# Expert layers on one core: the next unit's layer one issued ahead of this unit's layer two

## The chip, the core and the metric

The kernel runs on one core of a Trainium2 chip. A core has a matrix engine (TensorE, PE in the rows), three engines for elementwise work (VectorE or DVE, ScalarE or ACT, GpSimd or POOL) and a sync engine (SyncE, SP) that issues transfers. Each engine takes its instructions in order from its own queue, and they are kept in step by semaphores only: an instruction waits until a named counter has reached a value. TensorE reads SBUF and writes PSUM, a small memory of eight banks per partition, and another engine must read ("evict") the result before the bank is written again. The metric is the device time of one execution in microseconds, the median of several.

## The reference, cut to what matters

The kernel computes a small network on 4 x 1101 tokens of 64 features: a tokenizer, an mLSTM layer, a layer of eight dense experts, a Mamba layer and a layer with routed tokens, each behind a layernorm. The change concerns the experts alone:

```python
w = jax.nn.softmax(feat @ Wr + br, axis=-1)            # one weight per token position and expert
h = jnp.einsum('bfd,edh->bfeh', x, W1) + b1
h = jax.nn.relu(_bn(h, g1, be1, m1, v1))               # layer one
h = jnp.einsum('bfeh,ehk->bfek', h, W2) + b2
h = jax.nn.relu(_bn(h, g2, be2, m2, v2))               # layer two
y = jnp.einsum('bfeh,ehd->bfed', h, Wo) + bo           # layer three
return jnp.einsum('bfed,fe->bfd', y, w)                # weighted sum over the experts
```

## The kernel before

Two batches share the 128 partitions (64 features each), and the two pairs lie side by side, so that one tile of 128 x 736 holds both pairs for 368 token positions. There are NG = 3 such groups of positions and E = 8 experts: 24 **units** n, group n // 8, expert n % 8. Each of the five network layers is a stage that begins when the layernorm before it has ended; the experts' stage begins when the expert weights and the layernorm output are there and the router's weights are transposed, and ends when the sum of the last group has been added to the hidden state, on which the next layernorm works.

For one unit, with the names of the code:

- `layer1(n)` on TensorE: four matmuls (`both_pairs`, line 574) of 64 x 64 weights by 368 columns, one in each quarter of the array, into PSUM banks 2 and 3. In the trace each of these f32 matmuls is two records, so a layer is 8 records.
- `hidden1(n)` on ScalarE (L895, a helper line that all its activations share): batch norm and ReLU of banks 2 and 3 into one of two buffers `h1b`; it counts up `h1_ev`.
- `layer2(n)` on TensorE: the same matmuls on `h1b`, into banks 4 and 5. It waits for `h1_ev` and for `h2_ev` of the unit before, that is until banks 4 and 5 have been read.
- `hidden2(n)` on ScalarE: the same for banks 4 and 5 into `h2b`; it counts up `h2_ev`.
- `spread_weight(n)` on TensorE: one bf16 matmul (L592) that spreads the router's weight of the expert over the partitions, into bank 6 or 7 by turns.
- On VectorE one multiplication (L1488) of `h2b` by that weight into `hwb`; it counts up `hw_ready`.
- `layer3(n)` on TensorE: four matmuls on `hwb`, summed over the eight experts of a group in banks 0 and 1. With the eighth expert two bias matmuls (L604, four records) close the sum, VectorE adds it to the hidden state (L1493, L1495; it counts up `ffn_out`), and the next group's first `layer3` waits for that.

The order on each engine is the order in which this is written out. Line numbers are those of the kernel before.

Of the kernel before, what the change touches and what calls it, by code (L numbers as in the profile page):

```python
# [76 lines left out]
def build(nc, x, txt, wdft, wts, wexp, bn, out, dbg=None):  # L77
    lay, nw = places(WEIGHTS)
    elay, ne = places(EXPERTS)
    with ExitStack() as ctx:  # L80
# [5 lines left out]
        def s(name):  # L86

            if name not in sems:
                sems[name] = ctx.enter_context(nc.semaphore(name))
            return sems[name]  # L90
# [4 lines left out]
        def w(name):  # L95
            a, n = lay[name]
            return W_[:, a:a + n]
# [57 lines left out]
        def ew(name, e):  # L155
            a = elay[name][0] + e * 128
            return EW[:, a:a + 128]

        def twin(a, i):

            return a.rearrange("p a t -> p (a t)")[:, i * NPAIR * G:(i + 1) * NPAIR * G].rearrange("p (a t) -> p a t", a=NPAIR)
# [98 lines left out]
        def cols(k):  # L260
            return slice(k * G, (k + 1) * G)
# [22 lines left out]
        def seq_of(e):  # L284

            return e * 128, min(128, SP - e * 128)
# [50 lines left out]
        def ln_act(act, n, xc, sq, rs):  # L337
            for g in range(NGR + 1):
                if g < NGR:
                    ln_square(act, n, g, xc, sq)  # L340
                if g >= 1:
                    ln_log(act, n, g - 1, rs)
            ln_root(act, n, range(NGR), rs)
# [60 lines left out]
        def _(pe):  # L404
# [113 lines left out]
            for u in range(NPAIR * NT):  # L518
                n = seq_of(u % NT)[1]
# [48 lines left out]
            NX = NG * E  # L568

            def both_pairs(bank, weight, data, start, stop):  # L570

                for p in range(NPAIR):
                    for b2 in range(2):
                        last = nc.tensor.matmul(PS[half((b2 + p) % 2), bank + p, 0:G], weight[half(b2), 64 * b2:64 * b2 + 64],  # L574
                                                data[half(b2), p, :], start=start, stop=stop, skip_group_check=True)
                return last

            def layer1(n):
                if n >= 1:
                    pe.wait_ge(s("h1_ev"), n)  # L580
                both_pairs(2, ew("E1", n % E), P1[:, :, cols(n // E)], True, True).then_inc(s("l1_ps"), 1)

            def layer2(n):
                pe.wait_ge(s("h1_ev"), n + 1)
                if n >= 1:
                    pe.wait_ge(s("h2_ev"), n)
                both_pairs(4, ew("E2", n % E), twin(h1b, n % 2), True, True).then_inc(s("l2_ps"), 1)

            def spread_weight(n):
                if n >= 2:  # L590
                    pe.wait_ge(s("hw_ready"), n - 1)
                nc.tensor.matmul(PS[:, 6 + n % 2, 0:G], pick8[:, (n % E) * 128:(n % E + 1) * 128], wTb[:, cols(n // E)],  # L592
                                 start=True, stop=True).then_inc(s("spread_w"), 1)

            def layer3(n):
                k, e = n // E, n % E
                pe.wait_ge(s("hw_ready"), n + 1)
                if e == 0 and k >= 1:
                    pe.wait_ge(s("ffn_out"), k)
                last = both_pairs(0, ew("E3", e), twin(hwb, n % 2), e == 0, False)  # L600
                if e == E - 1:
                    pe.wait_ge(s("bias_weights"), 1)
                    for p in range(NPAIR):
                        last = nc.tensor.matmul(PS[:, p, 0:G], w("ebias"), wT[:, cols(k)], start=False, stop=True,  # L604
                                                skip_group_check=True)
                last.then_inc(s("l3_ps"), 1)

            layer1(0)
            spread_weight(0)
            for n in range(NX):  # L610
                layer2(n)
                if n + 1 < NX:
                    layer1(n + 1)
                    spread_weight(n + 1)
                if n >= 1:
                    layer3(n - 1)
# [254 lines left out]
            for b in range(B):  # L871
# [3 lines left out]
                for j in range(NT):  # L875
                    x_ = b * NT + j
                    n = 128 if j < NT - 1 else LAST
# [13 lines left out]
        def _(act):  # L891
            step = stepper(act, "act_step")

            def f(o, i, fn, **kw):
                return nc.scalar.activation(o, i, fn, **kw)  # L895
# [86 lines left out]
            for u in range(NPAIR * NT + 1):  # L982
                if u < NPAIR * NT:
                    n = seq_of(u % NT)[1]
# [43 lines left out]
            def hidden1(n):  # L1028
                act.wait_ge(s("l1_ps"), n + 1)
                if n >= 2:  # L1030
                    act.wait_ge(s("l2_ps"), n - 1)
                e = n % E
                f(twin(h1b, n % 2), PS[:, 2:4, 0:G], ACT.Relu, bias=bnb[:, 0, e:e + 1],
                  scale=bns[:, 0, e:e + 1]).then_inc(s("h1_ev"), 1)

            def hidden2(n):
                act.wait_ge(s("l2_ps"), n + 1)
                if n >= 2:
                    act.wait_ge(s("hw_ready"), n - 1)
                e = n % E  # L1040
                f(twin(h2b, n % 2), PS[:, 4:6, 0:G], ACT.Relu, bias=bnb[:, 1, e:e + 1],
                  scale=bns[:, 1, e:e + 1]).then_inc(s("h2_ev"), 1)

            hidden1(0)
            for n in range(NG * E):
                hidden2(n)
                if n + 1 < NG * E:
                    hidden1(n + 1)
            f(aneg[:, :], w("A_log"), ACT.Exp).then_inc(s("a_exp"), 1)
            ln_act(act, 3, P1, P2, P3)  # L1050

# [720 lines left out]
```

## Time and profile before

| | |
|---|---|
| median of 3 runs | 1097.47 us (1096.16 to 1099.6) |
| the profiled execution's own time | 1096.09 us |
| its span, first to last instruction | 1094.1 us |
| experts' stage, first matmul to the last addition | 358.8 to 435.7 us |
| granted TensorE clock, mean over the span | 0.729 of full speed |

The profile is of one execution. A row of the timeline gives start, duration, engine, line, operation, tiles and the count of instructions that were merged; in brackets stands how long the engine was idle before, and what ended the idle time. The end of a matmul is modelled, and consecutive matmuls overlap, so the time between two starts says more than a duration. PEld is the weight load of TensorE, which runs beside its matmuls.

### The profile page before, as it was taken

The page shows a single profiled execution, that of the slowest core. Times are in us where ns is not written, and L with a number is a line of the kernel's source. Part 1 is how long each engine was busy: PE and PEld are TensorE (multiplying, and loading weights), DVE is VectorE, ACT ScalarE, POOL GpSimd, SP SyncE. Part 2 cuts the span into 40 slices and gives each one's busy share as a digit, 9 for nine tenths or more (in the row PEclk, how much of TensorE's full clock was granted, in tenths as well). Part 3 has the DMA queues.
Part 4 walks back from the last instruction along what each step waited for, and adds up shares of the span by engine and source line. Part 5 has one row for each costly group of instructions (what it writes and reads, how often), then busy time and mean ns, then how long its engine had stood idle before and what let it go on. Part 6 is the DMA issues. An engine that isn't in the chain of part 4 may idle for free.

```text
span 1094.1 us, 11522 instructions
## 1 busy us (share of the span) xinstructions
PE 837.4 (77%) x3813; PEld 357.3 (33%) x3813; DVE 802.2 (73%) x1046; ACT 516.2 (47%) x1014; POOL 548.8 (50%) x357
## 2 busy tenths in 40 slices
PE   7782366586956898894888887788888887878887
PEld 4441134464924232441212111111111111114566
DVE  1246799866543234368999999999999999994366
ACT  1364330166344564575555555555555444445621
POOL 0010567730010000001999999999999999980100
PEclk9986576668656899897566677766667567569876
DMA  9000000610100000001100110110011011000001
GB/s 389 31 1 0 1 0 0 133 37 0 59 0 1 1 1 1 1 1 42 42 25 18 43 36 16 33 42 18 25 42 27 15 43 37 6 0 1 1 15 27
DMA packets 20504, 33.08 MB, mean 30 GB/s; under 512 B 10078, under 2 KB 19294, under 8 KB 19422
## 3 DMA queue, kind: packets, MB, share of 16 engines
q1 hardware_dynamic: 20446, 32.36, 10.5%
q8 instruction: 30, 0.49, 0.2%
q14 instruction: 28, 0.23, 0.1%
HBM read 17.57 MB, written 1.20 MB: 17 GB/s over the span
## 4 chain that ended last, share of the span: by engine, by line
PE 39%; DVE 31%; issue 12%; ACT 11%; POOL 4%; SPq 1%; DMA 1%; DVEq 0%; ACTq 0%; POOLq 0%
DVE pair_arrays L1586 14%; DVE pair_arrays L1570 5%; PE PS L748 4%; ACT pair_arrays L895 4%; PE PS L720 3%; PE PS L730 3%; PE PS L420 3%; ACT PS L895 3%; PE PS L574 3%; PE PS L840 2%; PE PS L510 2%; DVE pair_arrays L1392 2%; PE PS L481 2%; PE PS L866 2%; ACT token_weights L895 2%
## 5 line engine op out<-in xcount | busy, mean ns | idle before, releaser
L1250 POOL TENSOR_TENSOR pair_arrays<-pair_arrays 128x736 f32<-128x736 f32 x192 | 332.1, 1743 | 24.8 <-DVE pair_arrays L1586 24.5
L895 ACT ACTIVATE PS<-PS,A_negative 128x368 f32<-128x368 f32 x384 | 191.3, 538 | 130.0 <-PE PS L730 129.5
L1586 DVE TENSOR_TENSOR_SCAN pair_arrays<-PS,scan_carry,pair_arrays 128x368 f32<-128x368 f32 x256 | 235.8, 964 | 0.6 <-ACT PS L895 0.4
L1570 DVE TENSOR_TENSOR pair_arrays<-pair_arrays,PS 128x736 f32<-128x736 f32 x144 | 129.0, 895 | 8.6 <-PE PS L720 8.4
L748 PE MATMUL PS<-pair_arrays,weights 128*32 128x368 f32 x768 | 130.7, 704 | 1.5 <-POOL pair_arrays L1250 1.4
L1202 POOL TENSOR_TENSOR big<-pair_arrays 128x1104 f32<-128x1104 f32 (+15 forms) x32 | 55.9, 1768 | 141.5 <-DVE pair_arrays L1346 68.6
L1586 DVE TENSOR_TENSOR_SCAN pair_arrays<-PS,pair_arrays 128x368 f32<-128x368 f32 x128 | 110.3, 904 | 2.1 <-ACT PS L895 2.1
L720 PE MATMUL PS<-spread_rows,token_weights 96*128 96x368 bf16 x192 | 64.3, 428 | 37.9 <-DVE pair_arrays L1570 23.5
L1258 POOL TENSOR_TENSOR pair_arrays<-pair_arrays,token_weights 128x736 f32<-128x736 f32 x48 | 83.9, 1748 | 18.5 <-ACT token_weights L895 18.5
L720 PE MATMUL PS<-pair_arrays,token_weights 96*128 96x368 bf16 x192 | 69.9, 461 | 27.0 <-DVE pair_arrays L1570 21.2
L481 PE MATMUL PS<-big,weights 128*128 128x368 f32 (+15 forms) x192 | 61.8, 489 | 31.1 <-DVE big L1403 20.7
L1271 POOL TENSOR_TENSOR pair_arrays<-big 128x368 f32<-128x368 f32 x24 | 18.8, 805 | 133.0 <-PE PS L650 133.0
L730 PE MATMUL PS<-pair_arrays,token_weights 96*128 96x368 bf16 x192 | 71.0, 466 | 11.5 <-DVE pair_arrays L1586 9.6
L730 PE MATMUL PS<-spread_rows,token_weights 96*128 96x368 bf16 x192 | 64.3, 427 | 15.4 <-DVE pair_arrays L1586 14.1
L895 ACT ACTIVATE pair_arrays<-pair_arrays 128x69 f32<-128x69 f32 (+4 forms) x43 | 27.2, 636 | 101.9 <-DVE pair_arrays L1392 73.8
L895 ACT ACTIVATE pair_arrays<-PS,weights 128x368 f32<-128x368 f32 (+1 forms) x66 | 38.4, 594 | 57.4 <-PE PS L840 37.1
L574 PE MATMUL PS<-pair_arrays,big 64*64 64x368 f32 x576 | 57.5, 500 | 10.0 <-ACT pair_arrays L895 6.5
L481 PEld LDWEIGHTS PS<-big,weights 128*128 128x128 f32 x192 | 45.5, 288 | 47.8 <-issue 30.3
L895 ACT ACTIVATE pair_arrays<-PS,bn_shift,bn_scale 128x736 f32<-128x736 f32 x48 | 43.9, 960 | 33.9 <-PE PS L574 33.9
L895 ACT ACTIVATE scan_carry<-pair_arrays 128x2 f32<-128x2 f32 x128 | 26.3, 206 | 69.9 <-DVE pair_arrays L1586 69.8
L895 ACT ACTIVATE token_weights<-PS 128x736 f32<-128x736 f32 (+2 forms) x66 | 44.2, 670 | 28.1 <-PE PS L720 21.8
L1488 DVE TENSOR_TENSOR pair_arrays<-pair_arrays,PS 128x736 f32<-128x736 f32 x24 | 22.1, 921 | 45.3 <-ACT pair_arrays L895 45.3
(190 smaller groups left out, 1260.3 us busy)
## 6 DMA issues: line engine op xcount, KB each, us to landing
big<-in_x SPq DMA_DIRECT2D x4, 2048.0 KB, 17.5
big<-decay_rows SPq DMA_DIRECT2D x4, 1104.0 KB, 15.7
spread_rows<-pair_arrays SPq DMA_DIRECT2D x96, 46.0 KB, 2.0
pair_arrays<-pair_arrays SPq DMA_DIRECT2D x96, 46.0 KB, 1.9
spread_rows<-big SPq DMA_DIRECT2D x48, 46.0 KB, 1.9
pair_arrays<-big SPq DMA_DIRECT2D x48, 46.0 KB, 1.9
weights<-in_wts SPq DMA_DIRECT2D x1, 2204.0 KB, 18.1
big<-in_wexp SPq DMA_DIRECT2D x1, 1536.0 KB, 7.9
```

The costliest lines, as they stand in the source:

```text
L420: last = nc.tensor.matmul(PS[:, TOK_BANKS[b][i], 0:nm * V], Wtok[:, q].rearrange("p h o -> p (h o)"), xs[:, b, m0:m0 + nm, q, :], start=(q ...
L481: last = nc.tensor.matmul(PS[:, NG * p + k, 0:size], w("ones"), prod[n % 4][:, k * size:(k + 1) * size], start=True, stop=True)
L574: last = nc.tensor.matmul(PS[half((b2 + p) % 2), bank + p, 0:G], weight[half(b2), 64 * b2:64 * b2 + 64], data[half(b2), p, :], start=start ...
L720: last = nc.tensor.matmul(PS[:, 2 + h, 0:G], pick[:, (i // 2) * 128:(i // 2 + 1) * 128], high(stack[seg % 2][1][0:3 * DB, 2 * (i % 2) + h] ...
L730: last = nc.tensor.matmul(PS[:, 4 + 2 * (t % 2) + h, 0:G], pick[:, (i // 2) * 128:(i // 2 + 1) * 128], high(stack[seg % 2][0][0:3 * DB, 2 ...
L748: last = nc.tensor.matmul(PS[r:r + DB, seg % 2, 0:G], w("ysel")[:, (i // 2) * DB:(i // 2 + 1) * DB], hcbuf[t % NRING][:, h, :], start=Fals ...
L895: return nc.scalar.activation(o, i, fn, **kw)
L1202: nc.gpsimd.tensor_tensor(prod[n % 4][:, 0:NC * (L - lag)].rearrange("p (c r) -> p c r", r=L - lag), chunks(q_[:, p, :])[:, :, lag:L], chu ...
L1250: nc.gpsimd.tensor_tensor(hcbuf[t % NRING], hbuf[t % NRING], c4(seg).unsqueeze(1).to_broadcast([128, 2, G]), ALU.mult).then_inc(s("hc_read ...
L1258: nc.gpsimd.tensor_tensor(bx[t % NRING], b4(t // NSTEP).unsqueeze(1).to_broadcast([128, 2, G]), moved, ALU.mult).then_inc(s("bx_ready"), 1)
L1570: tt(bx[t % NRING], b4(seg).unsqueeze(1).to_broadcast([128, 2, G]), PS[:, 2:4, 0:G], ALU.mult).then_inc(s("b_used"), 1)
L1586: nc.vector.tensor_tensor_scan(hbuf[t % NRING][:, h, :], PS[:, 4 + 2 * (t % 2) + h, 0:G], bx[t % NRING][:, h, :], carry[:, a:a + 1] if k e ...
```

## The change

Two orders change, and nothing else. On TensorE, `layer1(n + 1)` is issued ahead of `layer2(n)`. On ScalarE, `hidden1(n + 1)` stands ahead of `hidden2(n)`. Instructions, buffers, banks and semaphore counts are the same.

```diff
@@ -608,9 +608,10 @@
             layer1(0)
             spread_weight(0)
             for n in range(NX):
+                if n + 1 < NX:
+                    layer1(n + 1)
                 layer2(n)
                 if n + 1 < NX:
-                    layer1(n + 1)
                     spread_weight(n + 1)
                 if n >= 1:
                     layer3(n - 1)
@@ -1043,9 +1044,9 @@
 
             hidden1(0)
             for n in range(NG * E):
-                hidden2(n)
                 if n + 1 < NG * E:
                     hidden1(n + 1)
+                hidden2(n)
             f(aneg[:, :], w("A_log"), ACT.Exp).then_inc(s("a_exp"), 1)
             ln_act(act, 3, P1, P2, P3)
```

On TensorE, one turn of the loop in the middle of the stage, before. The row that waits for `h2_ev,h1_ev` is the first matmul of `layer2(n)`, the one that waits for `h1_ev` alone that of `layer1(n + 1)`, L592 is `spread_weight(n + 1)`, and the L574 row that waits for `hw_ready` begins `layer3(n - 1)`:

```order
L574 MATMUL PS<-pair_arrays,big 64x368 [waits h2_ev,h1_ev]
L574 MATMUL PS<-pair_arrays,big 64x368 x3
L574 MATMUL PS<-pair_arrays,big 64x368 [waits h1_ev]
L574 MATMUL PS<-pair_arrays,big 64x368 x3
L592 MATMUL PS<-pair_arrays,big 128x368 [waits hw_ready]
L574 MATMUL PS<-pair_arrays,big 64x368 [waits hw_ready]
L574 MATMUL PS<-pair_arrays,big 64x368 x3
```

The same turn on TensorE in the changed kernel:

```order
L574 MATMUL PS<-pair_arrays,big 64x368 [waits h1_ev]
L574 MATMUL PS<-pair_arrays,big 64x368 x3
L574 MATMUL PS<-pair_arrays,big 64x368 [waits h2_ev,h1_ev]
L574 MATMUL PS<-pair_arrays,big 64x368 x3
L592 MATMUL PS<-pair_arrays,big 128x368 [waits hw_ready]
L574 MATMUL PS<-pair_arrays,big 64x368 [waits hw_ready]
L574 MATMUL PS<-pair_arrays,big 64x368 x3
```

The first two layers have changed places, each with its own waits; `spread_weight` and `layer3` stand where they stood.

On ScalarE from the stage's second eviction on, before. A row with `l1_ps` is a `hidden1`; the others, with `l2_ps` alone or with `hw_ready`, are `hidden2`:

```order
L895 ACTIVATE pair_arrays<-PS,bn_shift,bn_scale 128x736 [waits l2_ps]
L895 ACTIVATE pair_arrays<-PS,bn_shift,bn_scale 128x736 [waits l1_ps]
L895 ACTIVATE pair_arrays<-PS,bn_shift,bn_scale 128x736 [waits l2_ps]
L895 ACTIVATE pair_arrays<-PS,bn_shift,bn_scale 128x736 [waits l2_ps,l1_ps]
L895 ACTIVATE pair_arrays<-PS,bn_shift,bn_scale 128x736 [waits hw_ready,l2_ps]
```

The same place in the changed kernel (the helper's line is one further down there):

```order
L896 ACTIVATE pair_arrays<-PS,bn_shift,bn_scale 128x736 [waits l1_ps]
L896 ACTIVATE pair_arrays<-PS,bn_shift,bn_scale 128x736 [waits l2_ps]
L896 ACTIVATE pair_arrays<-PS,bn_shift,bn_scale 128x736 [waits l2_ps,l1_ps]
L896 ACTIVATE pair_arrays<-PS,bn_shift,bn_scale 128x736 [waits l2_ps]
L896 ACTIVATE pair_arrays<-PS,bn_shift,bn_scale 128x736 [waits l2_ps,l1_ps]
```

Each `hidden1` has moved one place up, past the `hidden2` of the unit before it.

## Rows read from the trace of the kernel before

**Rows 1.** The page: span, and each engine's busy time, share and instructions.

```profile
span 1094.1 us, 11522 instructions
...
PE 837.4 (77%) x3813; PEld 357.3 (33%) x3813; DVE 802.2 (73%) x1046; ACT 516.2 (47%) x1014; POOL 548.8 (50%) x357
```

**Rows 2.** The chain of waits in one unit: start, duration, engine and line.

```profile
368.08 0.89 PE PS L574 x8
...
369.02 0.60 issue
...
369.86 0.96 ACT pair_arrays L895
```

**Rows 3.** The timeline of the same unit, from one layer two to the next.

```profile
368.08 1.47 PE L574 MATMUL PS<-pair_arrays,big 64*64 64x368 f32 x16 [0.28 <-ACT pair_arrays L895]
368.44 0.15 PEld L574 LDWEIGHTS PS<-pair_arrays,big 64*64 64x64 f32 x4 [0.16 <-issue]
...
369.00 1.82 ACT L895 ACTIVATE pair_arrays<-PS,bn_shift,bn_scale 128x736 f32<-128x736 f32 x2 [0.97 <-PE PS L574]
...
369.48 0.33 PE L592 MATMUL PS<-pair_arrays,big 128*128 128x368 bf16 x1
...
369.74 0.85 PE L574 MATMUL PS<-pair_arrays,big 64*64 64x368 f32 x8
369.99 0.92 DVE L1488 TENSOR_TENSOR pair_arrays<-pair_arrays,PS 128x736 f32<-128x736 f32 x1 [1.87 <-ACT pair_arrays L895]
...
370.87 1.47 PE L574 MATMUL PS<-pair_arrays,big 64*64 64x368 f32 x16 [0.28 <-ACT pair_arrays L895]
```

**Rows 4.** Windows: busy time and count per engine, granted clock (PEclk), DMA share, GB/s.

```profile
358.80:434.00 75.20, 66.87 (x612) 22.11 (x612) 25.32 (x30) 43.99 (x49) 1.07 (x1) 0.96 0.01 1
...
360.00:364.00 4.00, 3.27 (x21) 0.90 (x17) 0.00 (x0) 1.92 (x2) 0.00 (x0) 0.50 0.00 0
...
372.00:376.00 4.00, 3.72 (x42) 1.12 (x34) 1.34 (x2) 3.03 (x4) 0.00 (x0) 1.00 0.00 0
```

**Rows 5.** The timeline at the start of the stage.

```profile
361.47 2.73 PE L574 MATMUL PS<-pair_arrays,big 64*64 64x368 f32 x16 [0.73 <-ACT pair_arrays L895]
...
363.05 0.96 ACT L895 ACTIVATE pair_arrays<-PS,bn_shift,bn_scale 128x736 f32<-128x736 f32 x1 [1.63 <-PE PS L574]
...
364.13 0.49 PE L592 MATMUL PS<-pair_arrays,big 128*128 128x368 bf16 x1
364.27 0.96 ACT L895 ACTIVATE pair_arrays<-PS,bn_shift,bn_scale 128x736 f32<-128x736 f32 x1 [0.26 <-PE PS L574]
```

**Rows 6.** The timeline where a group of eight units ends.

```profile
384.82 1.47 PE L574 MATMUL PS<-pair_arrays,big 64*64 64x368 f32 x16 [0.28 <-ACT pair_arrays L895]
...
387.26 1.50 PE L604 MATMUL PS<-pair_arrays,weights 128*128 128x368 f32 x4
...
388.69 1.47 PE L574 MATMUL PS<-pair_arrays,big 64*64 64x368 f32 x16
388.80 0.54 DVE L1493 TENSOR_TENSOR hidden<-PS,hidden 128x368 f32<-128x368 f32 x1 [1.15 <-PE PS L604]
...
389.35 1.09 DVE L1495 TENSOR_TENSOR hidden<-PS,hidden 64x368 f32<-64x368 f32 x2
...
390.59 2.36 PE L574 MATMUL PS<-pair_arrays,big 64*64 64x368 f32 x24 [0.17 <-DVE hidden L1495]
```

**Rows 7.** The timeline of the stage's last unit.

```profile
428.83 1.47 PE L574 MATMUL PS<-pair_arrays,big 64*64 64x368 f32 x16 [0.28 <-ACT pair_arrays L895]
...
430.75 0.92 DVE L1488 TENSOR_TENSOR pair_arrays<-pair_arrays,PS 128x736 f32<-128x736 f32 x1 [1.87 <-ACT pair_arrays L895]
431.72 0.21 PEld L574 LDWEIGHTS PS<-pair_arrays,big 64*64 64x64 f32 x8 [2.06 <-DVE pair_arrays L1488]
```

**Rows 8.** Windows of the Mamba scan stage, columns as in rows 4.

```profile
660.00:702.00 42.00, 31.37 (x144) 7.11 (x146) 41.69 (x51) 23.14 (x57) 41.02 (x27) 0.81 0.11 28
786.00:828.00 42.00, 34.82 (x139) 7.67 (x136) 41.23 (x49) 22.57 (x55) 39.10 (x25) 0.58 0.11 28
```

## Prediction

> **What bounds the kernel now.** I read the page first, for the span of 1094.1 us; no engine is busy for more than 77% of it, so the limits are those of single stages [rows 1]. The chain of waits then shows what limits the experts' stage. It runs from the 8 records of a layer, through a stretch called "issue", into an eviction on ScalarE, and from there to the next unit's layer two [rows 2]. The stage lies on the chain from end to end, so what it gains, the kernel gains, unless a later stage gives it back.
>
> The timeline of one unit says what the "issue" is [rows 3]. Layer two starts at 368.08 and layer one of the next unit follows at once (16 records). ScalarE starts at 369.00, 0.92 us after layer two's start, and does two evictions in 1.82 us: first `hidden2(n)`, then `hidden1(n + 1)`. The next layer two needs the second of them and starts at 370.87. So a turn is 0.92 + 1.82 + 0.05 = 2.79 us, and the "issue" of the chain is the time in which the needed `hidden1` stands behind `hidden2`, though layer one had long ended. TensorE is idle for 0.28 us of each turn by the bracket, but that is counted from a modelled end. 16 records take 1.47 us and 8 take 0.85 us, so 8 more, following at once, cost 0.62 us. In the turn shown the spread matmul starts at 1.40, layer three at 1.66, and with 0.62 us more TensorE could start the next layer at 2.28 us: 0.51 us earlier than it does. Six turns from 368.08 to 384.82 have the same length [rows 3, 6].
>
> **The change, part by part.** No instruction is added or removed. What moves is which eviction TensorE waits for.
>
> *Steady turns.* Call the start of `layer1(n + 1)` zero. `hidden1(n + 1)` starts at 0.92 and ends at about 1.88, and the next turn's `layer1` and `layer2` need it, which is covered by the 2.28 us of TensorE's own work. `hidden2(n)` follows and ends at 0.92 + 1.82 = 2.74. Two things wait for it. The next `layer2` needs its banks only 0.62 us into the next turn, at 2.90, so that wait is covered by 0.16 us. The multiplication on VectorE starts 0.03 us after the eviction (369.99 against 369.00 + 0.96) and takes 0.92 us, so `hw_ready` comes at 3.69; the handover to TensorE takes 0.05 us (430.75 + 0.92 to 431.72) [rows 3, 7], so 3.74. The next turn's `spread_weight` waits for it, and its place is 2.28 + 1.40 = 3.68. It is 0.06 us late, and behind it on TensorE's queue stand `layer3` and the next `layer1`. The loop over two turns closes at 3.74 + 0.26 + 0.62 = 4.62 us, so a turn takes 2.31 us on average, against 2.79: 0.48 us less. ScalarE with 1.82 us and VectorE with 0.92 us per turn stay below that.
>
> Sixteen turns are of this kind (n = 2 to 7, 10 to 15, 18 to 21): 16 x 0.48 = **7.7 us**.
>
> *The start.* The first turns run at a granted clock of 0.50 [rows 4], level 1.2 GHz. Before, the turn that starts at 361.47 ends its evictions with `hidden1(1)` at 364.27 + 0.96, and the two first turns last until 368.08, 6.61 us [rows 3, 5]. Now `hidden1(1)` takes the place of the eviction at 363.05 and is done at 364.01, so after the spread matmul at 364.13 `layer1(2)` can follow in 0.52 us (twice the 0.26 of full clock), at 364.65. If the clock rises where it did, near 365, the next turn costs TensorE's 2.28 us and some 0.3 us for the part at half clock and ends near 367.2: **0.85 us** gained.
>
> *Group ends.* The turn with the bias matmuls lasts from 384.82 to 388.69, 3.87 us [rows 6]. It is TensorE's own work (no bracket stands on the row at 388.69), so it gains nothing twice, and may lose the 0.06 us of the late spread matmul: -0.1 us. In the turn behind it the first `layer3` of the group waits for VectorE's additions, and starts at 390.59, 1.90 us into the turn instead of 1.66. Before, the eviction hid this wait; now the turn is 1.90 + 0.62 = 2.52 us: 0.27 us gained, twice: **0.5 us**.
>
> *The end.* The last `layer2` has no `layer1` ahead of it and waits for `hidden2(22)`, which ends where `hidden1(23)` ended: 2.79 us again. From the row at 428.83 on, everything is as before. `layer3(22)` is later, by the multiplication, but `layer3(23)` still comes after it, at 2.89 us (431.72) [rows 7]. Nothing gained.
>
> Sum: 7.7 + 0.85 - 0.1 + 0.5 = **9.0 us**. No transfer, no POOL or SyncE instruction of the stage moves past another; all later stages start that much earlier. The profiled execution took 1096.09 us (span plus 2.0 us around it), which gives 1087.1; it lies 1.4 us below the median of the runs, from which the sum gives 1088.5. I forecast **1088.0 us**.
>
> **What the trace of before does not show.** The junction from `layer3` to a `layer1` that waits for nothing: it has always waited for ScalarE. Its cost is bounded below by nothing, as between layer two and layer one now, whose loads (0.15 us at 368.44) lie inside the run of 16 matmuls [rows 3], and above by the 0.21 us of a layer's exposed weight loads [rows 7]. I take nothing, since the same array quarters change their weights there. A gain is excluded, as the 0.62 us is already the pace of overlapped matmuls. A second unknown is the check of `h2_ev` that now stands between two layers that run on; it is at most one handover of 0.05 us where its count is already reached. With both at their upper end a turn is 2.57 us and the sum is 16 x 0.22 + 0.85 + 0.5 = 4.9 us.
>
> The Trainium skill ("TensorE: Matmul & The Clock Gate", Part 3, What overlaps and what doesn't) speaks against the first of these: weight loads overlap matmuls in flight only if they go to other rows of the array. A layer here uses all rows, so by that rule the loads of a `layer1` right behind `layer3` would lie bare, and with the 0.21 us the sum would be 9.0 - 3.4 = 5.6 us. The loads that lie inside the run of 16 matmuls say otherwise here.
>
> **Rivals.**
> 1. *The junction costs (a new wait takes part of the gain).* 4.9 us, 1091.9 by the own time and the median between them (1091.2 and 1092.6). For it: TensorE's busy time, 66.87 us of 75.20 in the stage [rows 4], would leave no more than 8.3 us if it were real work. Against it: the 0.62 us pace of layers that follow each other.
>    On this the Trainium skill ("Trainium Kernel Development and Optimization", Performance Expectations) says that matmul busy time is a bad metric of how near a kernel is to its limit, because matmuls are pipelined. The rows at 1.47 and 0.85 us agree.
> 2. *Slower: the clock falls inside the stage.* At half clock TensorE's own 2.28 us double to 4.56, where the old order needed 2.79 at full clock; a turn then costs 2.25 us more than the 2.31 forecast, so four such turns (9.0 / 2.25) use up the gain, and six make the kernel slower by over 0.3%. With half of the turns at 0.50, 12 x 2.25 - 9.0 = 18 us are lost: 1106 us. For it: in the scan stage the clock goes up and down under a busy TensorE (0.81 and 0.58 in two windows [rows 8]). Against it: with the present gaps the stage holds 1.00 (372 to 376 [rows 4]), and the change only closes gaps.
> 3. *No change: the gain is given back in the scan stage.* The clock there is another one in each execution. VectorE is busy for 41.69 and 41.23 of 42 us at either clock, but does 51 instructions in the one and 49 in the other window [rows 8], 4% in pace for 0.23 of clock; a mean clock lower by 0.07 over the some 480 us would cost 1.2%, 5.8 us, and leave 3.2 us: 1094. Nothing ties this to the change, and the three runs differ by 3.4 us in all.
>
> **How the numbers follow.** The forecast, with a gain of 7 to 10.5 us, gets 0.72, and its own range is 1086 to 1090.5. Rival 1 gets 0.16, rival 3 gets 0.05, rival 2 gets 0.03, and the same luck with the clock to the other side, over 10.5 us, 0.04. The range of 1085.0 to 1092.5 takes in rival 1 and most of that luck. A measurement of this kernel tells some 0.3% (3.3 us) from no change: faster 0.92 (forecast, rival 1, luck), same 0.05, slower 0.03.
>
> **What would show it.** In the changed kernel's timeline a steady turn has 2.3 us between the starts of two layers one, with the spread matmul waiting briefly, if at all, for VectorE; the brackets that name ScalarE before L574 are gone, except at the last layer two. The turns with bias matmuls keep their 3.87 us, and the turn behind each has its 2.52. From the stage's first matmul to the last addition are 68 us instead of 77. Turns of 2.5 us with weight loads bare in front of layer one would show rival 1, a granted clock below 1.00 between 368 and 424 rival 2, a stage shorter by 9 us in a kernel that is not rival 3. I am wrong if the chain through ScalarE is still there with the orders changed, that is, if `hidden2` is needed earlier than I think.

## The result, and the profile after

The changed kernel takes 1088.15 us (median of 6, 1084.41 to 1088.56) against 1098.74 us before (6 runs, 1096.16 to 1100.02): a ratio of 0.990, 95% interval 0.9881 to 0.9918. The profiled execution has a span of 1085.4 us, 8.7 us less than before.

The chain of waits of the changed kernel, in two steady turns (before: [rows 2]):

```profile
377.12 0.33 PE PS L592
377.45 2.02 PE PS L574 x24
379.47 0.26 PE PS L592
379.73 2.02 PE PS L574 x24
...
381.75 0.33 PE PS L592
```

In these turns there is no eviction left on it, and no "issue" above 0.01 us; evictions stand on it only in the first two turns of the stage and at its end. TensorE's own work fills the turn: the spread matmul, then 24 records of layers three, one and two at a stretch. The timeline of the same turn (before: [rows 3]):

```profile
376.57 1.82 ACT L896 ACTIVATE pair_arrays<-PS,bn_shift,bn_scale 128x736 f32<-128x736 f32 x2 [0.46 <-PE PS L574]
377.12 0.10 PEld L592 LDWEIGHTS PS<-pair_arrays,big 128*128 128x128 bf16 x1 [0.65 <-DVE pair_arrays L1489]
...
377.38 2.09 PE L574 MATMUL PS<-pair_arrays,big 64*64 64x368 f32 x24
...
378.42 0.92 DVE L1489 TENSOR_TENSOR pair_arrays<-pair_arrays,PS 128x736 f32<-128x736 f32 x1 [1.35 <-ACT pair_arrays L896]
...
379.39 0.10 PEld L592 LDWEIGHTS PS<-pair_arrays,big 128*128 128x128 bf16 x1 [0.57 <-DVE pair_arrays L1489]
...
381.74 0.10 PEld L592 LDWEIGHTS PS<-pair_arrays,big 128*128 128x128 bf16 x1 [0.64 <-DVE pair_arrays L1489]
...
384.02 0.10 PEld L592 LDWEIGHTS PS<-pair_arrays,big 128*128 128x128 bf16 x1 [0.57 <-DVE pair_arrays L1489]
```

Read the starts of the spread matmul's weight load (L592): 377.12, 379.39, 381.74, 384.02, so turns of 2.27, 2.35 and 2.28 us, where they were 2.79. The bracket in front of it has a new name, VectorE; its idle time of 0.65 and 0.57 us by turns shows the late multiplication, 0.08 us in every second turn (0.57 us is what this load waits in any case behind the layer ahead of it). ScalarE is now the engine that waits, 0.46 us ahead of the pair of evictions shown and 0.53 us ahead of the next.

The end of a group and the end of the stage (before: [rows 6, 7]):

```profile
384.02 0.33 PE L592 MATMUL PS<-pair_arrays,big 128*128 128x368 bf16 x1
...
385.06 1.50 PE L604 MATMUL PS<-pair_arrays,weights 128*128 128x368 f32 x4
...
387.90 0.33 PE L592 MATMUL PS<-pair_arrays,big 128*128 128x368 bf16 x1
...
388.40 2.09 PE L574 MATMUL PS<-pair_arrays,big 64*64 64x368 f32 x24 [0.17 <-DVE hidden L1496]
...
390.42 0.33 PE L592 MATMUL PS<-pair_arrays,big 128*128 128x368 bf16 x1
...
421.41 1.71 PE L574 MATMUL PS<-pair_arrays,big 64*64 64x368 f32 x16 [0.36 <-ACT pair_arrays L896]
...
427.16 1.09 DVE L1496 TENSOR_TENSOR hidden<-PS,hidden 64x368 f32<-64x368 f32 x2
```

The turn with the bias matmuls lasts from 384.02 to 387.90, 3.88 us as before; the one behind it 2.52 us, with its layer three waiting for the additions. At 421.41 stands the one layer two that still waits for ScalarE.

The rows from which the stage's length and the first turns are read, in the changed kernel:

```profile
360.37 1.50 PE L574 MATMUL PS<-pair_arrays,big 64*64 64x368 f32 x8 [1.66 <-issue]
...
363.03 2.73 PE L574 MATMUL PS<-pair_arrays,big 64*64 64x368 f32 x16 [0.73 <-ACT pair_arrays L896]
...
370.14 0.33 PE L592 MATMUL PS<-pair_arrays,big 128*128 128x368 bf16 x1
```

The same for the kernel before, with the spread matmul that opens its turn with the bias matmuls:

```profile
358.81 1.51 PE L574 MATMUL PS<-pair_arrays,big 64*64 64x368 f32 x8 [1.67 <-issue]
...
386.22 0.33 PE L592 MATMUL PS<-pair_arrays,big 128*128 128x368 bf16 x1
...
434.60 1.09 DVE L1495 TENSOR_TENSOR hidden<-PS,hidden 64x368 f32<-64x368 f32 x2
```

The first matmul of the stage starts at 360.37 and the last addition ends at 427.16 + 1.09 = 428.25: 67.88 us, against 358.81 to 435.69, 76.88 us, before. That is 9.0 us less. The stretches around the stage are not the same from execution to execution, although their code is: the stage began at 358.8 us before and at 360.4 us here, and at up to 365.6 us in the runs below.

### The profile page after: what moved, and what is told of

It reads as the page before. It is cut to its first block, busy times and chain, and to the rows that moved or that the text cites. A ratio compares the mean times of both kernels' runs of the same rounds, so it can differ in the third digit from the quotient of the medians.

```text
span 1085.4 us, 11522 instructions
## 1 busy us (share of the span) xinstructions
PE 833.5 (77%) x3813; PEld 359.2 (33%) x3813; DVE 802.3 (74%) x1046; ACT 516.7 (48%) x1014; POOL 549.0 (51%) x357
## 4 chain that ended last, share of the span: by engine, by line
PE 39%; DVE 32%; issue 12%; ACT 9%; POOL 6%; SPq 1%; DMA 1%; DVEq 0%; POOLq 0%; ACTq 0%
DVE pair_arrays L1587 14%; DVE pair_arrays L1571 5%; PE PS L574 4%; PE PS L749 3%; PE PS L420 3%; PE PS L731 3%; PE PS L721 3%; ACT PS L896 2%; POOL pair_arrays L1251 2%; PE PS L841 2%; PE PS L510 2%; ACT pair_arrays L896 2%; DVE pair_arrays L1393 2%; PE PS L481 2%; PE PS L867 2%
## 5 line engine op out<-in xcount | busy, mean ns | idle before, releaser
L1571 DVE TENSOR_TENSOR pair_arrays<-pair_arrays,PS 128x736 f32<-128x736 f32 x144 | 129.0, 896 | 7.9 <-PE PS L721 7.6
L721 PE MATMUL PS<-pair_arrays,token_weights 96*128 96x368 bf16 x192 | 68.4, 452 | 28.0 <-DVE pair_arrays L1571 22.3
L731 PE MATMUL PS<-pair_arrays,token_weights 96*128 96x368 bf16 x192 | 69.5, 457 | 13.7 <-DVE pair_arrays L1587 11.9
L896 ACT ACTIVATE pair_arrays<-PS 64x256 f32<-64x256 f32 (+5 forms) x48 | 19.9, 426 | 77.8 <-PE PS L420 20.1
L574 PE MATMUL PS<-pair_arrays,big 64*64 64x368 f32 x576 | 53.6, 495 | 4.3 <-issue 1.7
```

Of the source, the lines that this page charges most:

```text
L721: last = nc.tensor.matmul(PS[:, 2 + h, 0:G], pick[:, (i // 2) * 128:(i // 2 + 1) * 128], high(stack[seg % 2][1][0:3 * DB, 2 * (i % 2) + h] ...
L731: last = nc.tensor.matmul(PS[:, 4 + 2 * (t % 2) + h, 0:G], pick[:, (i // 2) * 128:(i // 2 + 1) * 128], high(stack[seg % 2][0][0:3 * DB, 2 ...
L1571: tt(bx[t % NRING], b4(seg).unsqueeze(1).to_broadcast([128, 2, G]), PS[:, 2:4, 0:G], ALU.mult).then_inc(s("b_used"), 1)
```

## The experiments

The stage's length, from its first L574 matmul to the end of the last addition to the hidden state, is worked out from two rows of each profile. It is the better gauge for a stage, since the time of a whole execution carries the other stages' scatter; but each length is that of one profiled execution (two of the changed kernel give 67.88 and 67.9 us). Line numbers shift by the lines that a run adds.

| run | stage, us | against its parent | median time, us (runs) |
|---|---|---|---|
| before | 76.88 | | 1098.74 to 1099.31 (four medians, of 6 to 17 runs) |
| changed kernel | 67.88 | | 1088.15 (6) |
| changed kernel again | 67.9 | +0.0 | 1089.30 (4) |
| TensorE's order alone | 90.10 | +13.2 on before | 1109.69 (4) |
| ScalarE's order alone | 91.84 | +15.0 on before | 1110.62 (4) |
| before, short copy on ScalarE | 80.81 | +3.9 | 1098.21 (10) |
| changed, short copy on ScalarE | 67.87 | 0.0 | 1087.47 (4) |
| before, long copy on ScalarE | 90.8 | +13.9 | 1109.03 (4) |
| changed, long copy on ScalarE | 69.2 | +1.3 | 1088.03 (4) |
| before, spread matmul twice | 77.19 | +0.3 | 1097.71 (10) |
| changed, spread matmul twice | 70.31 | +2.4 | 1088.30 (4) |
| changed, new end of the stage | 66.67 | -1.2 | 1088.25 (6) |
| changed, layer three later | 66.58 | -1.3 | 1088.71 (6) |
| both, with the bias earlier still | 65.1 | -2.8 | 1085.81 (4) |

My theory: before, TensorE waited in each turn for two evictions in a row, because the one that it needed stood behind the other; with both orders turned round, both evictions lie beside TensorE's work, which then sets the turn. Two rivals: one of the two edits alone does it, and the gain lies in something other than ScalarE's order (an engine with slack was blamed).

### Each half of the change by itself

On TensorE the changed order, on ScalarE the old one:

```diff
+                if n + 1 < NX:
+                    layer1(n + 1)
                 layer2(n)
                 if n + 1 < NX:
-                    layer1(n + 1)
                     spread_weight(n + 1)
```

> The new order on TensorE alone; ScalarE still evicts layer two of a unit before layer one of the next. Theory (the two orders must match, since each engine waits for the other in order): layer two ends 1.47 us into the turn, ScalarE starts it at 1.54, and only behind it hidden1, which ends at 1.54 + 1.82 = 3.36; the next layer one starts at 3.41. A turn takes 3.41 us instead of 2.79, so some 20 turns lose 0.62 us: about 12 us slower than before, 1110 us. Rival (the gain lies in TensorE's order alone, because layer one is issued early): as fast as the changed kernel, about 1088 us.

On TensorE the old order, on ScalarE the changed one:

```diff
-                hidden2(n)
                 if n + 1 < NG * E:
                     hidden1(n + 1)
+                hidden2(n)
```

> The new order on ScalarE alone; TensorE still issues layer two before the next layer one. Theory: hidden1 waits for layer one, which ends 1.47 us into the turn, and hidden2 stands behind it although layer two has long ended; both are done at 3.36, and the next layer two needs the banks that hidden2 reads. 3.41 us a turn again: about 12 us slower than before, 1110 us. Rival (the gain lies in ScalarE's order alone): about 1088 us.

Each half alone makes the kernel slower: 1109.69 us (ratio 1.0081, 1.0058 to 1.0104) and 1110.62 us (1.0105, 1.0084 to 1.0126). The timeline with TensorE's order alone, one turn:

```profile
387.24 1.47 PE L574 MATMUL PS<-pair_arrays,big 64*64 64x368 f32 x16 [0.90 <-ACT pair_arrays L896]
...
388.77 1.82 ACT L896 ACTIVATE pair_arrays<-PS,bn_shift,bn_scale 128x736 f32<-128x736 f32 x2 [1.59 <-PE PS L574]
...
390.65 1.47 PE L574 MATMUL PS<-pair_arrays,big 64*64 64x368 f32 x16 [0.90 <-ACT pair_arrays L896]
```

The turn is 3.41 us, as expected: ScalarE starts 1.53 us into the turn instead of 0.92, because the eviction at its head needs the second of the two layers, and TensorE then waits for both evictions. With ScalarE's order alone the timeline shows the mirror image, and turns of 3.49 us, 0.08 us more than expected:

```profile
387.21 1.47 PE L574 MATMUL PS<-pair_arrays,big 64*64 64x368 f32 x16 [0.98 <-ACT pair_arrays L895]
...
388.74 1.82 ACT L895 ACTIVATE pair_arrays<-PS,bn_shift,bn_scale 128x736 f32<-128x736 f32 x2 [1.67 <-PE PS L574]
...
390.70 1.47 PE L574 MATMUL PS<-pair_arrays,big 64*64 64x368 f32 x16 [0.98 <-ACT pair_arrays L895]
```

The rival that one edit alone brings the gain is out: here the two engines, which wait for each other in order, must take the units in the same order.

### Where the slack lies: a copy on ScalarE, a matmul on TensorE

The same load was put on the kernel before and on the changed one. First on ScalarE, behind each `hidden2`:

```diff
                   scale=bns[:, 1, e:e + 1]).then_inc(s("h2_ev"), 1)
+                if n >= 2:
+                    act.wait_ge(s("padded"), n - 1)
+                f(padding[:, n % 2], w("ident"), ACT.Copy).then_inc(s("padded"), 1)
```

> The kernel before, with one more copy of 128 x 128 on ScalarE behind each hidden2 (24 copies, estimated at 0.2 to 0.3 us each between the 0.22 us of the 128 x 32 row and the 0.54 us of the 128 x 368 rows; nothing uses the result). Theory (before, ScalarE's two evictions are the chain): the copy lies between hidden2 and the hidden1 that TensorE waits for, and some 20 turns grow by all of it, 4 to 6 us slower. Rival (ScalarE has slack, the stage was bound by something else): no change.

> The changed kernel with the same copy behind each hidden2. Theory (now TensorE's own work is the chain): ScalarE is idle for 0.46 to 0.53 us at that place in each turn, the copy fits in, and the time is that of the changed kernel, about 1088 us, within 1 us. Rival (ScalarE is still on the chain, only in another order): 4 to 6 us slower than the changed kernel, 1092 to 1094 us.

In the kernel before, one turn on ScalarE and the next layer two:

```profile
376.62 0.30 ACT L896 ACTIVATE padding<-weights 128x128 f32<-128x128 f32 x1
...
376.82 0.95 ACT L896 ACTIVATE pair_arrays<-PS,bn_shift,bn_scale 128x736 f32<-128x736 f32 x1
377.83 0.21 PEld L575 LDWEIGHTS PS<-pair_arrays,big 64*64 64x64 f32 x8 [1.12 <-ACT pair_arrays L896]
```

The copy (`padding` in the rows) starts at 376.62 and the `hidden1` behind it at 376.82, 0.20 us later, and TensorE (its weight load at 377.83) still waits for that eviction. The stage grew by 3.9 us, 0.20 us in each of some 20 turns. In the changed kernel the copy falls into ScalarE's idle time, of which 0.26 us are left in this turn:

```profile
376.00 0.30 ACT L897 ACTIVATE padding<-weights 128x128 f32<-128x128 f32 x1
...
376.57 1.82 ACT L897 ACTIVATE pair_arrays<-PS,bn_shift,bn_scale 128x736 f32<-128x736 f32 x2 [0.26 <-PE PS L575]
377.12 0.10 PEld L593 LDWEIGHTS PS<-pair_arrays,big 128*128 128x128 bf16 x1 [0.64 <-DVE pair_arrays L1493]
```

Its stage is 67.87 us long, as without the copy. So the stages answer as the theory said. The whole time of the first run did not: 1098.21 us, ratio 0.9992 (0.9979 to 1.0006), where 4 to 6 us more were expected. That is why the load was made larger, with a copy of 704 columns in place of the 128, into a tile that the stage does not use:

```diff
-                f(padding[:, n % 2], w("ident"), ACT.Copy).then_inc(s("padded"), 1)
+                f(stack_own[:, n % 2, 0:704], W_[:, 0:704], ACT.Copy).then_inc(s("padded"), 1)
```

> The kernel before with one copy of 128 x 704 on ScalarE behind each hidden2, into a tile that the stage doesn't use. The copy of 128 x 128 made a turn 0.20 us longer, an eviction of 736 columns 0.87 us; 704 columns should cost 0.83 us. Theory (the evictions are the chain, and what lies between them is paid in full, in the stage and in the time): turns of 3.62 us, the stage 16 to 17 us longer than before, 93 to 94 us, the time 1112 to 1116 us. Rival (what the stage loses is given back in other stages, as the whole time of the run with the short copy would have it): the stage is as long as that, the time under 1105 us.

> The changed kernel with the same copy of 128 x 704 behind each hidden2. Theory (ScalarE has 2.31 - 1.73 = 0.58 us of room in a turn, and beyond that it becomes the chain): three activations take 0.87 + 0.87 + 0.83 = 2.57 us, so a turn is 2.57 us and the stage 4 to 5 us longer than in the changed kernel, 72 to 73 us, the time about 1092 us: a quarter of what the same copy costs before. Rival (ScalarE has more room, or none): 68 us or 84 us for the stage.

In the kernel before, two turns' layer two:

```profile
379.85 1.47 PE L574 MATMUL PS<-pair_arrays,big 64*64 64x368 f32 x16 [0.96 <-ACT pair_arrays L895]
...
383.32 1.47 PE L574 MATMUL PS<-pair_arrays,big 64*64 64x368 f32 x16 [0.96 <-ACT pair_arrays L895]
```

A turn now takes 3.47 us and the stage 13.9 us more, less than the 16 to 17 expected, since the copy costs 0.68 us and not 0.83. The time is 1109.03 us, ratio 1.0090 (1.0066 to 1.0114), between what the theory (1112 to 1116 us) and the rival (under 1105 us) expected: most of what the stage lost shows in the time, but not all. In the changed kernel the stage grew by 1.3 us and the time by nothing (1088.03 us, beside 1089.30 us of the changed kernel on that chip). Its timeline, with the copy into `spread_rows`:

```profile
379.81 1.84 ACT L896 ACTIVATE pair_arrays<-PS,bn_shift,bn_scale 128x736 f32<-128x736 f32 x2
380.27 0.10 PEld L592 LDWEIGHTS PS<-pair_arrays,big 128*128 128x128 bf16 x1 [0.66 <-DVE pair_arrays L1492]
...
381.50 0.83 ACT L896 ACTIVATE spread_rows<-weights 128x704 f32<-128x704 f32 x1
...
382.19 1.86 ACT L896 ACTIVATE pair_arrays<-PS,bn_shift,bn_scale 128x736 f32<-128x736 f32 x2
...
382.65 0.10 PEld L592 LDWEIGHTS PS<-pair_arrays,big 128*128 128x128 bf16 x1 [0.66 <-DVE pair_arrays L1492]
```

No bracket is left on ScalarE: it is at its limit of 2.38 us a turn (379.81 to 382.19), and the turn is that long, against 2.31 without the copy. The same copy costs the old order 13.9 us and the new one 1.3. ScalarE had 0.6 us of room in each turn, as expected; I had only put the copy's price too high.

Then on TensorE, the spread matmul of each unit twice:

```diff
-                nc.tensor.matmul(PS[:, 6 + n % 2, 0:G], pick8[...], wTb[...], start=True, stop=True).then_inc(s("spread_w"), 1)
+                for _ in range(2):
+                    last = nc.tensor.matmul(PS[:, 6 + n % 2, 0:G], pick8[...], wTb[...], start=True, stop=True)
+                last.then_inc(s("spread_w"), 1)
```

> The kernel before, with the spread matmul of each unit done twice on TensorE (24 more bf16 matmuls; estimated at 0.15 to 0.26 us of TensorE's time each, the 0.26 us being the slot of the one there is). Theory (before, TensorE has 0.51 us of slack in a turn): steady turns keep their 2.79 us; the bias turns and the first turns at half clock grow, under 1.5 us in all. Rival (TensorE was at its limit before, as its busy time of 66.87 of 75.20 us reads): 4 to 6 us slower.

> The changed kernel with the spread matmul of each unit done twice. Theory (now TensorE's own work is the chain): every turn grows by the second matmul, less the 0.03 us for which the first waited for VectorE, so 3 to 5.5 us over the changed kernel's 1088 us. Rival (the wait for VectorE's multiplication is the chain, and TensorE has slack): about 1088 us.

The stage of the kernel before grew by 0.3 us, that of the changed kernel by 2.4 us. In the kernel before the steady turn stays at 2.79 us:

```profile
376.65 0.11 PEld L593 LDWEIGHTS PS<-pair_arrays,big 128*128 128x128 bf16 x2 [0.57 <-issue]
...
379.44 0.11 PEld L593 LDWEIGHTS PS<-pair_arrays,big 128*128 128x128 bf16 x2 [0.57 <-issue]
```

The timeline of the changed kernel, where the second matmul lengthens each turn to 2.43 us and VectorE's lateness is gone (its bracket is 0.57 us in each turn):

```profile
380.87 0.11 PEld L593 LDWEIGHTS PS<-pair_arrays,big 128*128 128x128 bf16 x2 [0.57 <-DVE pair_arrays L1491]
...
383.30 0.11 PEld L593 LDWEIGHTS PS<-pair_arrays,big 128*128 128x128 bf16 x2 [0.57 <-DVE pair_arrays L1491]
```

It costs 0.15 us of TensorE per turn, the lower end of the estimate, so the stage grew by less than the 3 us forecast; in the time, 1088.30 us, it can't be seen, and the 3 to 5.5 us expected there did not come. In the stage's length the loads cross: what sits on ScalarE is paid before and, up to its room, hidden after; what sits on TensorE is hidden before and paid after. The bound has moved from ScalarE's order to TensorE's work.

### What is left, and a faster version

Two experiments take away the waits that remain in the changed kernel. In the first, layer three comes a unit later (the weighted values get three buffers, and VectorE's addition to the hidden state moves one unit back), and the spread matmul, which also waits for VectorE, moves behind it in the turn:

```diff
                 layer2(n)
+                late = n >= 2 and (n - 2) % E == 0
+                if n >= 2 and not late:
+                    layer3(n - 2)
                 if n + 1 < NX:
                     spread_weight(n + 1)
-                if n >= 1:
-                    layer3(n - 1)
+                if late:
+                    layer3(n - 2)
+            layer3(NX - 2)
             layer3(NX - 1)
```

> The changed kernel with layer three a unit later (three buffers for the weighted values instead of two) and the spread matmul behind it in the turn, so that TensorE asks for VectorE's multiplication 0.62 us later. Theory (every second turn takes 2.35 us instead of 2.28 because the spread matmul waits for the multiplication): all steady turns take 2.28 us, and the turns behind the bias turns lose their wait of 0.24 us for the additions; about 1 us less than the changed kernel in the stage's length by the trace, and not to be told apart in the time, 1087 us. Rival (the alternation of 2.28 and 2.35 us has another cause, such as the handover of ScalarE): the turns still alternate.

Its timeline shows starts of the spread matmul at equal distances of 2.28 us:

```profile
378.30 0.33 PE L592 MATMUL PS<-pair_arrays,big 128*128 128x368 bf16 x1
...
380.58 0.33 PE L592 MATMUL PS<-pair_arrays,big 128*128 128x368 bf16 x1
...
382.86 0.33 PE L592 MATMUL PS<-pair_arrays,big 128*128 128x368 bf16 x1
```

The alternation is gone once TensorE asks for the multiplication later, so it was the multiplication's lateness. The stage is 66.58 us, 1.3 us shorter; the time, 1088.71 us, does not show it.

In the second, the last layer two goes into banks 2 and 3 and no longer waits for `hidden2(22)`, and the bias matmuls stand ahead of the last layer three:

```diff
-                both_pairs(4, ew("E2", n % E), ...)
+                both_pairs(4 if n < NX - 1 else 2, ew("E2", n % E), ...)
...
+                at_end = n == NX - 1
+                if at_end:
+                    for p in range(NPAIR):
+                        nc.tensor.matmul(PS[:, p, 0:G], w("ebias"), wT[:, cols(k)], start=False, stop=False, ...)
                 pe.wait_ge(s("hw_ready"), n + 1)
```

> The changed kernel with two edits at the end of the stage: the bias matmuls of the last group stand ahead of the last layer three instead of behind it, and the last layer two goes into banks 2 and 3, which are free by then, so that it needn't wait for hidden2 of unit 22. Theory (there the chain is layer two, eviction, multiplication, layer three, bias, addition, with TensorE idle): 1.45 us of bias matmuls move into TensorE's wait, and the last layer two starts some 0.8 us earlier; the stage is 2.2 us shorter than in the changed kernel, 65.7 us against 67.9 by the trace, and the time about 1086 us. Rival (the multiplication of unit 22 holds VectorE, and the last one can't start earlier): 1.4 us shorter only.

The stage is 1.2 us shorter, not 2.2. The timeline of its end says why, and it is neither my theory nor my rival:

```profile
422.20 0.85 PE L574 MATMUL PS<-pair_arrays,big 64*64 64x368 f32 x8 [0.61 <-DVE pair_arrays L1494]
...
422.65 0.92 DVE L1494 TENSOR_TENSOR pair_arrays<-pair_arrays,PS 128x736 f32<-128x736 f32 x1 [0.51 <-ACT pair_arrays L901]
...
422.98 1.50 PE L600 MATMUL PS<-pair_arrays,weights 128*128 128x368 f32 x4
424.41 0.21 PEld L574 LDWEIGHTS PS<-pair_arrays,big 64*64 64x64 f32 x8 [0.52 <-issue]
```

The last multiplication ends at 422.65 + 0.92 = 423.57, but TensorE is in the bias matmuls until 424.41: they stand behind layer three of unit 22, which had waited for VectorE until 422.20, while TensorE idled for 0.61 us. So the last version puts them ahead of that layer three, and takes the later layer three as well (shown against that run):

```diff
+            bias(NG - 1, False)
             layer3(NX - 2)
             layer3(NX - 1)
```

> The changed kernel with layer three a unit later and the spread matmul behind it (as in the run with layer three later), the last layer two in banks 2 and 3, and the bias matmuls of the last group ahead of layer three of unit 22, so that they run while VectorE multiplies and not behind that layer three. Theory (steady turns at TensorE's own 2.28 us, and at the end TensorE's 0.62 + 0.62 + 1.43 + 0.62 + 0.85 us without a gap): the stage takes about 65 us, 2.9 us less than in the changed kernel, and the time is about 1085.5 us. Rival (the multiplication of the last unit, not TensorE, sets the end): 66.5 us, as with layer three later alone.

The stage is 65.1 us long and the time 1085.81 us (1084.39 to 1087.19, 4 runs), ratio 0.9879 (0.9862 to 0.9895) to before. On that chip the changed kernel took 1089.30 us:

> The changed kernel itself, on the chip of these runs, to set beside them. Theory: 67.9 us for the stage again, since its turns hang on the durations of its own instructions, and 1086 to 1090 us for the time, since the stretches ahead of and behind the stage took between 1017 and 1023 us together in the runs so far. Rival (the stage's length also varies from execution to execution): over 0.5 us off 67.9.

The four runs of each do not overlap (1087.19 at most, 1089.02 at least), so this version is some 3 us faster than the changed kernel, of which the stage accounts for 2.8 us. That is near the scatter between kernels: the changed kernel with the long copy, whose stage is 1.3 us longer, took 1.3 us less on the same chip.

## Why the prediction was right

**What bounded the stage.** Two evictions in a row behind layer two: shown by the short and the long copy on ScalarE, of which the old order pays 0.20 and 0.68 us a turn, and by TensorE's second spread matmul, which it hides.

**The steady turns.** The prediction closed the loop over VectorE in 4.62 us for two turns, 0.06 us more than twice TensorE's own 2.28; 2.28 and 2.35 us were measured. The sign that would have shown it wrong did not come: the pair of evictions at 376.57 ends at 378.39, and by the pace of 0.62 us a layer the next layer two starts at 377.38 + 1.24 = 378.62 (an estimate), so `hidden2` is in time. Six turns from spread matmul to spread matmul take 384.02 - 370.14 = 13.88 us, and took 386.22 - 369.48 = 16.74 us: 2.86 us gained, forecast 6 x 0.48 = 2.88.

**The start** gained 0.9 us (from the matmul behind the first eviction to the spread matmul at 370.14 are 7.11 us, and were 8.01), forecast 0.85. The term rested on the clock rising where it did, and it did: the granted clock went from 0.50 to 0.90 and more some 6.2 us into the stage in both profiles. One more bracket with ScalarE's name is left there than the prediction said, at 363.03. **Group ends**: 3.88 and 2.52 us, forecast 3.87 and 2.52. **The end**: no gain, and a loss of under 0.1 us. The sum, 9.0 us, is what the stage became shorter. That the time came out within 0.2 us of the forecast is partly luck: the median fell by 10.6 us, 1.6 more than the stage, but from 1098.74 us in six runs and not from the 1097.47 us of three from which the forecast started.

**The junction from layer three to layer one** costs nothing: 24 records follow one another in 2.09 us, 0.62 us more than 16 in 1.47. Rival 1 is out. The Trainium skill ("TensorE: Matmul & The Clock Gate", Part 3, What overlaps and what doesn't) says that weight loads overlap matmuls in flight only on other rows of the array; in the strict reading that I weighed, by which the loads of a layer on the same rows would lie bare, these 2.09 us do not agree with it.

**The clock** stayed at 1.00 in all windows of the stage behind the first turns, with TensorE busy for 4.00 us of 4.00 between 376 and 380:

```profile
376.00:380.00 4.00, 4.00 (x46) 1.48 (x42) 1.84 (x2) 3.02 (x5) 0.00 (x0) 1.00 0.00 0
```

Rival 2 did not come. Its price had a slip: a loss of 18 us on the 1097.47 us of before gives 1115 us, not 1106. **Rival 3** did not come either, but the scan stage does scatter by that order. The scan stage of two of the runs, whose code is the same:

```profile
508.30:975.00 466.70, 387.17 (x1546) 84.80 (x1544) 456.51 (x538) 246.03 (x558) 441.17 (x282) 0.63 0.11 27
```

```profile
513.50:976.60 463.10, 377.35 (x1546) 83.14 (x1544) 456.14 (x538) 246.41 (x558) 441.58 (x283) 0.68 0.11 28
```

The first is of the changed kernel with the short copy, the second of that with the long one: 3.6 us between granted clocks of 0.63 and 0.68, with the same 1546 matmuls. The clock need not be all of it: between the starts of the first and the last scan instruction of VectorE these two took 465.8 and 462.1 us, but the run with ScalarE's order alone 464.2 us, also at 0.68. A gain of 9 us is clear of that, one of 2 or 3 us hardly.

**What stays open.** The time outside the stage is not the same for all kernels: the median less the stage is 1021.9 to 1022.4 us before, 1020.3 and 1021.4 for the changed kernel, but 1017.4 with the short copy in the kernel before and 1018.2 with the long one. So with the short copy the stage got 3.9 us longer and the time 1.1 us shorter; with the long one they got 13.9 and 9.9 us longer. Two things on record go with it. In the profiles the part behind the stage lasts 658.4 us before, 654.2 with the short copy and 654.8 with the long one (in these three executions the part ahead of the stage differs by 3.6 and 3.8 us the other way). And the mean granted clock is 0.734 to 0.744 in the ten runs with the short copy, 0.707 to 0.730 in the thirteen of before beside them. Neither shows a cause: why a longer stage should be followed by a higher clock, and whether the clock gives the time back, stays open, since no run here held it fixed.

## What to carry to other kernels

Where two engines hand work to and fro in order, look at which of two results the waiting engine needs, and whether it stands second in the other's queue: here the row to see was an "issue" in the chain between two evictions. Turn both queues round together: here either alone put the wait on the other side and lost more (13 to 15 us of the stage) than the pair gained (9). And gauge an edit by the length of its stage, from its first to its last row, when the whole time scatters by as much as the edit is worth; but claim the gain in the time only where the time shows it, as the short copy warns.

## What the runs showed of the hardware

An activation between two others costs less than its duration: the copy of 128 x 128 lasts 0.30 us and lengthened the turn by 0.20 us, the copy of 128 x 704 lasts 0.78 us in the kernel before and lengthened it by 0.68 us, and two evictions of 0.96 us take 1.82 us. The Trainium skill ("ScalarE: Activation LUTs", What ACT_TABLE_LOAD costs) says that activations back to back overlap by about 93 ns, and the trace agrees with 0.10 us.

A second bf16 matmul of 368 columns with the same weights takes 0.15 us of TensorE at full clock, against the 0.26 us of the first one's slot (from 377.12 to 377.38 in the changed kernel): the rest of that slot I read as the cost of changing weights and tiles, which no run here measured by itself.
